# Two expert projections moved ahead of attention work on TensorE, in a state-space scan with routed attention

## The diff under test

In step 12 TensorE projects experts 6 and 7 and then turns the weights pt23; before, pt23 stood between the two experts. In step 13 it projects expert 8 and then forms pv; before, pv came first. The table of bank uses is put in the same order; the banks themselves, and the programs of the other engines, stay as they were.

```diff
-EXPERT_AHEAD = (6, 9, 10, 11, 12)
+EXPERTS_AHEAD = {6: 1, 9: 1, 10: 1, 11: 1, 12: 2, 13: 1}
...
-    ("project", "e6.0:1 e6.1:3"), ("attend", "pt23:0"), ("project", "e7.0:2 e7.1:1"),
-    ("attend", "pv:3"), ("project", "e8.0:2 e8.1:1"),
+    ("project", "e6.0:1 e6.1:3 e7.0:2 e7.1:1"), ("attend", "pt23:0"),
+    ("project", "e8.0:2 e8.1:1"), ("attend", "pv:3"),
...
-                    for e in experts[:1] if n in EXPERT_AHEAD else []:
+                    for e in experts[:EXPERTS_AHEAD.get(n, 0)]:
                         project(i, e)
...
-                    for e in experts[1:] if n in EXPERT_AHEAD else experts:
+                    for e in experts[EXPERTS_AHEAD.get(n, 0):]:
                         project(i, e)
```

## What the kernel has to compute

```python
# scan, per sequence; n = 16 states
A_bar = exp(dt_t[:, :, None] * A)
h = A_bar * h + dt_t[:, :, None] * B_t[:, None, :] * x_t[:, :, None]
y_t = einsum('bdn,bn->bd', h, C_t)                  # x = x + y + x_norm * D
# routed attention
rw = gating(hidden, sim_matrix, gates)              # (b, t, 16)
q = einsum('bte,bted->btd', rw, einsum('btc,ecd->bted', hidden, q_proj))   # k, v alike
attn = softmax(causal(q @ k.T / 8)) @ v
mixed = attn[:, :, None, :] * rw[..., None]
x = x + einsum('bted,edc->btc', mixed, o_proj)
```

## Baseline

| | |
|---|---|
| time, median of 3 runs | 1447.1 us (1446.92 to 1447.91) |
| profiled execution, own time | 1445.91 us |
| its span | 1444.1 us |
| TensorE matmul busy | 1257.4 us, 87% |
| VectorE busy | 1290.8 us, 89% |
| GpSimd busy | 1265.5 us, 88% |
| ScalarE busy | 893.0 us, 62% |
| chain that ended last | PE 48%, DVE 30%, issue 10%, ACT 5%, POOL 5%, DMA 1% |

### Profiler output for the unedited kernel

How to read it: one execution, slowest core, us unless ns; L and a number is a source line. 1 busy time by engine, 2 the same in 40 slices (tenths; PEclk the granted TensorE clock), 3 DMA queues, 4 the chain that set the end, 5 groups by cost and what they waited for, 6 DMA issues and landing times.

```text
span 1444.1 us, 29495 instructions
## 1 busy us (share of the span) xinstructions
PE 1257.4 (87%) x10743; PEld 1092.7 (76%) x10743; DVE 1290.8 (89%) x2808; ACT 893.0 (62%) x1902; POOL 1265.5 (88%) x621
## 2 busy tenths in 40 slices
PE   3445969899998989999898989989898998989998
PEld 1334857888787877878787887878787887878886
DVE  7888999999999999999999999999999999999651
ACT  3756658575766758575775857576675847666201
POOL 4989979999999999999999999999999999997222
PEclk8555989999999999999999999999999999999998
DMA  7040404325160513316060432516051341603032
GB/s 257 15 161 1 149 1 133 75 74 149 30 192 9 164 51 123 99 31 192 19 182 23 140 82 56 166 31 192 1 169 53 108 115 30 178 16 61 16 78 70
DMA packets 65923, 133.32 MB, mean 92 GB/s; under 512 B 4401, under 2 KB 54770, under 8 KB 57330
## 3 DMA queue, kind: packets, MB, share of 16 engines
q1 hardware_dynamic: 63474, 123.03, 27.8%
q0 software_dynamic: 2304, 8.39, 3.1%
HBM read 113.58 MB, written 9.44 MB: 85 GB/s over the span
## 4 chain that ended last, share of the span: by engine, by line
PE 48%; DVE 30%; issue 10%; ACT 5%; POOL 5%; DMA 1%; DVEq 0%; SPq 0%; POOLq 0%; ACTq 0%
PE mb L1105 21%; DVE h L850 13%; PE hT L1092 8%; PE mb L1124 5%; DVE acc L902 4%; PE mb L1133 4%; PE mb L1114 3%; PE mb L1211 3%; POOL v L455 2%; DVE y L869 2%; POOL yside L467 2%; PE mb L1227 2%; PE mb L1235 2%; ACT ytmp L561 2%; DVE late L869 1%
## 5 line engine op out<-in xcount | busy, mean ns | idle before, releaser
L455 POOL TENSOR_TENSOR v<-u,bb 128x1024 f32<-128x1024 f32 x256 | 623.2, 2438 | 0.1
L850 DVE TENSOR_TENSOR_SCAN h<-abar,v 128x512 f32<-128x512 f32 x512 | 621.6, 1215 | 1.3 <-ACT abar L549 1.2
L549 ACT ACTIVATE abar<-dt,negA 128x512 f32<-128x512 f32 x512 | 355.5, 695 | 340.6 <-DVE h L850 335.5
L1105 PE MATMUL mb<-whi,xhi 128*128 128x192 f16 x2048 | 505.6, 247 | 1.0 <-DVE acc L902 0.8
L1105 PE MATMUL mb<-wlo,xhi 128*128 128x192 f16 x2048 | 505.5, 247 | 0.0
L1105 PE MATMUL mb<-whi,xlo 128*128 128x192 f16 x2048 | 505.3, 247 | 0.0
L467 POOL TENSOR_TENSOR yside<-yside,ytmp 128x768 f32<-128x768 f32 x224 | 425.4, 1899 | 70.1 <-ACT ytmp L561 69.3
L1092 PE MATMUL hT<-ident,h 128*128 128x128 f32 x2048 | 286.8, 286 | 133.7 <-ACT ytmp L561 79.9
L1092 PEld LDWEIGHTS hT<-ident,h 128*128 128x128 f32 x2048 | 240.3, 148 | 168.7 <-DVE h L850 136.5
L902 DVE SCALAR_TENSOR_TENSOR acc<-mb,rws,acc 128x192 f32<-128x192 f32 x896 | 313.4, 411 | 39.8 <-PE mb L1105 37.8
L561 ACT ACTIVATE ytmp<-hT,cs 128x256 f32<-128x256 f32 x720 | 286.7, 465 | 42.7 <-DVE y L869 24.5
(11 more groups left out here) (133 smaller groups left out, 1148.1 us busy)
## 6 DMA issues: line engine op xcount, KB each, us to landing
bb<-b_rows SPq DMA_DIRECT2D x64, 1024.0 KB, 9.1
late<-rw_rows SPq DMA_DIRECT2D x60, 512.0 KB, 7.4
xt<-x_dram SPq DMA_DIRECT2D x16, 512.0 KB, 6.0
y_next<-xt POOLq DMA_DIRECT2D x16, 512.0 KB, 4.5
out_dram<-outt SPq DMA_DIRECT2D x15, 512.0 KB, 2.9
late<-Wqkv_dram SPq DMA_DIRECT2D x1, 3072.0 KB, 11.9
v<-rw_rows SPq DMA_DIRECT2D x4, 512.0 KB, 9.8
wo<-Wo_dram SPq DMA_DIRECT2D x1, 1024.0 KB, 7.6
```

Source lines behind the costliest of these rows:

```text
L455: g.tensor_tensor(v[:, n % 4], u[:, i % 2], bb[:, n, :].unsqueeze(1).broadcast_to([P, CH, L]), ALU.mult).then_inc(v_done, 1)
L549: a.activation(abar[half][:], dt[:, i % 2, half, :], ACT.Exp, scale=negA[:, half, n:n + 1]).then_inc(abar_done, 1)
L850: w.tensor_tensor_scan(h[:, n % 2, half, :], abar[half][:], v[:, n % 4, half, :], 0.0, ALU.mult, ALU.add).then_inc(scan_done, 1)
L1105: ins = m.matmul(dst, s[:, xs, c, t * P:(t + 1) * P], wt[:, c, e * QKV:(e + 1) * QKV], start=j == 0, stop=j == len(parts) - 1)
```

## Expected

TensorE and VectorE were taken to bound the kernel in turn in each batch's last four states. 1447.1 - 18.6 (14 x 1.33 us of VectorE waits) + 2.8 (GpSimd's later load) = 1431 us, range 1425 to 1446.

## On the chip

Faster: a run takes 1.2% less time than it did.

The changed kernel takes 1430.28 us (1426.43 to 1432.55, 4 runs) against 1447.01 us (1445.41 to 1447.91) before: ratio 0.9883, 95% interval 0.9858 to 0.9908, so 16.7 us less.

What follows compares the result with a forecast made beforehand.

Steps and rivals of the forecast that it cites:

- Expert 7 gains 0.43 us and expert 8 gains 0.90; 1.33 us in all.: In each batch's last four states, expert 7 is full 0.43 us earlier; VectorE's 0.65 and 0.25 us expert 8 waits vanish.
- That the two gains add up: For VectorE in each batch's last four states: expert 7's 0.43 and expert 8's 0.90 us sum to 1.33 us an iteration.
- 14 iterations.: Iterations that project and attend: each gains 1.33 us on the path, 14 x 1.33 = 18.6 us.
- GpSimd's later load takes 0.2 us back in each iteration, 2.8 us.: Spread routing weights land later, near GpSimd's first head mixing; slow landings delay the last readout, 0.2 us each, 2.8 in all.

## Afterwards

### Why the prediction was right

The prediction said 1431 us, by 14 iterations x 1.33 us of vanished VectorE waits, less 0.2 us each for GpSimd; measured were 1430.28 us, ratio 0.9883 (0.9858 to 0.9908). The direction and the mechanism held. That the total was met within 1 us is luck: errors in three terms cancelled.

**The main cause.** VectorE is on the path in steps 12 and 13, and it stood there waiting for the products of experts 7 and 8, because TensorE did attention work first that nobody needed so soon. With the two projections ahead of that work, three of its four waits there are gone: VectorE goes through these steps 1.52 us sooner (0.44 with expert 7, 1.08 with expert 8, from start to start of its instructions), and the iteration's period, from one start of ScalarE's work on the statistics to the next, fell by 1.54 us, from 82.58 to 81.04, where TensorE's clock was full. A run that kept the new order and gave VectorE 1.32 us of extra statistics behind expert 8 had a period 1.31 us longer and took 1446.74 us, about the time before the change (1447.01). So what the new order on TensorE won is VectorE's time.

**"Expert 7 gains 0.43 us and expert 8 gains 0.90; 1.33 us in all."** Right in cause, and right in size for expert 7, where 0.44 was measured; for expert 8 it was low, 1.08 in place of 0.90. There the idle times shown before VectorE's two additions were added up (0.65 + 0.25), and these start from the shown end of the instruction before. Instructions that follow each other without a wait start about 0.09 us before that end (a scan of 1.22 us, followed 1.13 us later), so each of these two waits cost about 0.09 us more than is shown for it. The distance from start to start holds it all.

**That the two gains add up** held for the change, not for its parts. With expert 7 moved alone the kernel took 1451.09 us, slower than before: the wait won at expert 7 came back at expert 8 (1.23 us in place of 0.65), since expert 8 ended on TensorE where it had. With expert 8 moved alone it took 1437.03 us. Here a wait taken out of the chain gave nothing until the next one was moved as well.

**"14 iterations."** Mis-sized: it was 12. In the two profiled executions the starts of the iterations drew 16.15 us apart over twelve of them, and then only 0.1 and 0.4 us in the last two that project and attend. In the first of those VectorE has no statistics of a next input to make behind expert 8, 1.3 us less work. With experts 7 and 8 it still won 1.53 us, but then it got ahead of TensorE and waited for the next experts, and 1.18 us were lost again there. VectorE in the timeline of the kernel after, in that iteration:

```profile
1231.22 1.22 DVE L850 TENSOR_TENSOR_SCAN h<-abar,v 128x512 f32<-128x512 f32 x1
...
1234.97 0.74 DVE L902 SCALAR_TENSOR_TENSOR acc<-mb,rws,acc 128x192 f32<-128x192 f32 x2 [0.17 <-PE mb L1105]
1235.96 0.74 DVE L902 SCALAR_TENSOR_TENSOR acc<-mb,rws,acc 128x192 f32<-128x192 f32 x2 [0.25 <-PE mb L1105]
1236.95 0.74 DVE L902 SCALAR_TENSOR_TENSOR acc<-mb,rws,acc 128x192 f32<-128x192 f32 x2 [0.25 <-PE mb L1105]
```

The scan follows expert 8 directly, and the waits stand at experts 9 and 10; before the change the four halves of these two experts were added in one block, without a wait. This suggests a bound for the idea too: about the time won here was all that TensorE left room for.

**"GpSimd's later load takes 0.2 us back in each iteration, 2.8 us."** This term was wrong. The later load came, and GpSimd waits for it in every iteration, mostly 0.7 to 1.3 us, not only where a load lands late. But the step from GpSimd's delay to the batch's last readout failed: that wait is hardly on the path. With the mixing moved behind GpSimd's next sum the wait vanished and the kernel took 1430.12 us, the same. At full clock the periods are 81.04 to 81.24 us with the wait and 81.04 to 81.06 without, so it costs at most 0.2 us in some iterations. GpSimd has room for it: of the 16.4 us of waiting that vanished in that run, 14.9 came back as waits for ScalarE.

**What stood in the place of that term** was not foreseen: TensorE's clock fell in 6 of 12 iterations after the change, in 3 of 12 before, at 0.5 to 0.6 us each; three more of them are about 1.7 us. So 12 x 1.53 - 1.7 = 16.7 us is about what the starts of the iterations show (16.15), against 18.6 - 2.8 = 15.8 in the prediction. That 16.7 is also the difference of the medians is chance: the two profiled executions are only 14.4 us apart. The changed kernel was 0.5 us later where the twelve iterations begin, and behind the last iteration's start it took 103.9 us against 102.1, with a mean granted clock of 0.95 against 0.96; the cause of these 1.8 us stays open.

### What to carry to other kernels

Where several engines are busy for nine tenths of the time, look at the order on the producing engine: work whose result is needed later should not stand ahead of a product that another engine is already waiting for, even if the first engine never idles. Follow the consumer's waits as a chain: two waits in sequence may have to be moved together, and the gain ends where the other engine's pace lies (here, it seems, soon after 1.5 us). Measure a wait from start to start of the instructions around it, and count the iterations in which the waiting engine really is on the path.

### What the runs showed of the hardware

TensorE's clock fell in the middle of a kernel in which TensorE is busy for 87% of the span. In the kernel before, two instructions of TensorE's timeline, and then windows of TensorE (us, busy us and instructions, granted clock, DMA share, GB/s):

```profile
700.33 1.06 PE L1092 MATMUL hT<-ident,h 128*128 128x128 f32 x8 [0.88 <-DVE h L850]
702.18 0.17 PE L1162 MATMUL mb<-simhi,xhi 128*128 128x16 f16 x1 [0.79 <-DVE xlo L1021]
```

```profile
702.00:703.00 1.00, 0.82 (x25) 0.99 0.00 0
703.00:704.00 1.00, 1.00 (x3) 0.50 0.00 0
704.00:705.00 1.00, 1.00 (x4) 0.50 0.00 0
...
706.00:707.00 1.00, 1.00 (x5) 0.80 0.00 0
707.00:708.00 1.00, 1.00 (x6) 1.00 0.00 0
```

From about 703 to 706.4 us the granted clock is 0.50 (1.2 of 2.4 GHz), at the start of an output projection (the products of wo with mixT); just ahead TensorE had waited twice, 0.88 us for a scan and 0.79 us for VectorE's part of the split input. In the other iterations the same waits stand there and the clock stays at 1.00 (0.88 and 0.79 us again at 617.8 and 619.6 us). An iteration with the dip is 0.5 to 0.6 us longer (83.05 to 83.17 us against 82.54 to 82.58 before). The clock fell in 3 of 12 iterations before the change and in 6 after it, in 9 with the projection of expert 8 alone moved, and in 2 with the statistics of the changed kernel made twice. Why it strikes in one iteration and not in the next, and whether the change made it more frequent or only shifted it, these runs leave open. The Trainium skill, "TensorE: Matmul & The Clock Gate", section "Part 1: The HAM clock gate", says that the gate passes either half of the pulses or all; the 0.50 and 1.00 here agree.
